# Order of the first loads: the tokens alone, the large weights behind them, the third layer's weights as a load of their own

### What does this kernel compute?

```python
for l in range(6):                                   # attention stack, all in 128 x 128 per batch
    h = layernorm(x, gamma[l], beta[l])
    q, k, v = split(h @ w_qkv[l], 3)
    q, k = softmax(q, axis=1), softmax(k, axis=2)
    out = einsum('bic,bij->bjc', q, einsum('bic,bjc->bij', k, v))
    x = out @ w_out[l] + b_out[l] + x
x = layernorm(x0 + x)
x = layernorm(x + decoder(context, x))               # 16 heads, self, cross, feed-forward of 512
x = layernorm(x + layernorm(x + relu(x @ w1 + b1) @ w2 + b2))
```

### Which lines change?

SyncE waits until `own` has landed before it issues anything else. The weights of layers 2 to 5, one load before, become layer 2 alone, with a semaphore of its own, and layers 3 to 5, and the context is issued between them. ScalarE sums the weights of layers 2 to 5 in the half-steps 2, 4, 6 and 8 in place of 2, 3, 4 and 5. TensorE waits for the semaphore that fits the layer.

```diff
 def sync_program(sp, m, s, a):
     sp.dma_start(m.own[:, :], a.own).then_inc(s.own_in, 16)
+    sp.wait_ge(s.own_in, 16)
     sp.dma_start(m.w_layer[:, 1, :], a.w_layer[:, 1, :]).then_inc(s.w_second_in, 16)
-    sp.dma_start(m.w_layer[:, 2:, :], a.w_layer[:, 2:, :]).then_inc(s.w_layers_in, 16)
+    sp.dma_start(m.w_layer[:, 2, :], a.w_layer[:, 2, :]).then_inc(s.w_third_in, 16)
     sp.dma_start(m.context[:, :, :], a.context).then_inc(s.context_in, 16)
+    sp.dma_start(m.w_layer[:, 3:, :], a.w_layer[:, 3:, :]).then_inc(s.w_layers_in, 16)
     sp.dma_start(m.w_att[:, :, :], a.w_att).then_inc(s.w_att_in, 16)
...
         if k == 1:
             act.wait_ge(s.w_second_in, 16)
             weight_centers(1)
-        if 2 <= k < DEPTH:
-            act.wait_ge(s.w_layers_in, 16)
-            weight_centers(k)
+        if k % 2 == 0 and 2 <= k < 2 * DEPTH - 2:
+            act.wait_ge(s.w_third_in if k == 2 else s.w_layers_in, 16)
+            weight_centers(k // 2 + 1)
         context(*first)
...
     def features(b, l):
         pe.wait_ge(s.xn_ready[b], l + 1)
         transpose(b, 1, m.xn[b][:, :], s.T_done[b])
-        pe.wait_ge((s.w_first_in, s.w_second_in)[l] if l < 2 else s.w_layers_in, 16)
+        pe.wait_ge((s.w_first_in, s.w_second_in, s.w_third_in)[l] if l < 3 else s.w_layers_in, 16)
```

More of the change, by code:

```diff
@@ L162, in by_batch @@
         return [[ctx.enter_context(nc.semaphore(f"{name}_{b}")) for b in range(B)] for name in names.split()]
-    (s.own_in, s.context_in, s.rows_in, s.b_out_in, s.w_first_in, s.w_second_in, s.w_layers_in) = single(
-        "own_in context_in rows_in b_out_in w_first_in w_second_in w_layers_in")
+    (s.own_in, s.context_in, s.rows_in, s.b_out_in, s.w_first_in, s.w_second_in, s.w_third_in, s.w_layers_in) = single(
+        "own_in context_in rows_in b_out_in w_first_in w_second_in w_third_in w_layers_in")
     (s.w_att_in, s.w1_in, s.w2_in, s.stored) = single(
```

### What did one profiled run look like?

One profiled execution on the slowest core, in us unless ns is written; L12 is line 12 of the kernel. 1 busy time (PEld: TensorE's weight loads), 2 busy tenths in 40 slices (PEclk: granted clock), 3 DMA queues, 4 the chain that ended last, 5 costly groups with the idle time before them and its releaser, 6 DMA issues.

```text
span 105.8 us, 1976 instructions; the slowest of 8 cores (104.6 to 105.8 us)
## 1 busy us (share of the span) xinstructions
PE 84.5 (80%) x651; PEld 62.1 (59%) x651; DVE 60.7 (57%) x213; ACT 61.3 (58%) x217; POOL 33.4 (32%) x89
## 2 busy tenths in 40 slices
PE   5986988988889888896797976887795789798820
PEld 3765875667757666574276534635544569497710
DVE  1065666676666765765196358538728905527672
ACT  3215557676576654753079549939949983454510
POOL 7773343420235324642500002301300501642510
PEclk9999999999999999999999999999999999999997
DMA  1988898000000000000000000000000000000001
GB/s 17 252 246 289 282 258 280 28 3 3 0 0 0 0 0 0 0 6 0 0 0 0 6 0 0 3 0 3 6 0 0 0 0 6 0 0 0 0 0 50
DMA packets 1606, 4.60 MB, mean 43 GB/s; under 512 B 182, under 2 KB 700, under 8 KB 1468
## 3 DMA queue, kind: packets, MB, share of 16 engines
q1 hardware_dynamic: 1440, 4.21, 13.7%
q10 hardware_dynamic: 156, 0.27, 1.1%
HBM read 4.34 MB, written 0.13 MB: 42 GB/s over the span
## 4 chain that ended last, share of the span: by engine, by line
PE 48%; DVE 23%; ACT 14%; issue 5%; DMA 4%; POOL 4%; DVEq 0%; POOLq 0%
PE psum L798 16%; PE psum L795 7%; ACT prob L719 6%; ACT ek L628 5%; PE psum L842 5%; DVE hT L416 4%; PE psum L948 4%; PE psum L967 4%; DMA own<-in_own 4%; DVE nkmax L421 3%; POOL rstd L337 3%; DVE negmax L507 3%; PE psum L1011 3%; DVE stats L492 2%; PE psum L954 2%
## 5 line engine op out<-in xcount | busy, mean ns | idle before, releaser
L719 ACT ACTIVATE prob<-psum,negmax 128x128 f32<-128x128 f32 x64 | 17.4, 423 | 9.0 <-DVE negmax L507 9.0
L507 DVE TENSOR_REDUCE negmax<-psum 128x4 f32<-128x512 f32 x16 | 10.3, 676 | 10.4 <-PE psum L948 10.4
L337 POOL TENSOR_TENSOR rstd<-mv,minus_half 128x1 f32<-128x1 f32 x9 | 5.0, 552 | 34.1 <-DVE mv L494 34.1
L267 POOL TENSOR_TENSOR rstd<-var,minus_half 128x1 f32<-128x1 f32 x12 | 6.6, 550 | 23.0 <-DVE var L392 23.0
L803 PE MATMUL psum<-fill 128*128 128x256 bf16 x77 | 11.9, 310 | 1.2 <-DVE fill L374 1.2
L628 ACT ACTIVATE ek<-psum,nkmax 128x128 f32<-128x128 f32 x12 | 4.4, 368 | 12.7 <-DVE nkmax L421 12.7
L954 PE MATMUL psum<-ident,prob 128*128 128x128 f32 x64 | 9.9, 278 | 1.1 <-ACT prob L719 0.7
L803 PEld LDWEIGHTS psum<-fill 128*128 128x128 bf16 x77 | 8.5, 112 | 3.7 <-DVE fill L374 1.2
L954 PEld LDWEIGHTS psum<-ident,prob 128*128 128x128 f32 x64 | 7.2, 141 | 2.5 <-ACT prob L719 2.5
L416 DVE TENSOR_SCALAR hT<-psum,own 128x128 f32<-128x128 f32 x12 | 4.9, 409 | 5.6 <-PE psum L795 5.6
L798 PE MATMUL psum<-w_layer,hT 128*128 128x128 f32 x24 | 5.9, 326 | 2.7 <-DVE hT L416 2.7
(11 more groups left out here) (130 smaller groups left out, 196.7 us busy)
## 6 DMA issues: line engine op xcount, KB each, us to landing
w_layer<-in_w_layer SPq DMA_DIRECT2D x1, 1024.0 KB, 8.9
w<-in_w SPq DMA_DIRECT2D x2, 512.0 KB, 15.1
row<-in_rows SPq DMA_DIRECT2D x1, 896.0 KB, 13.6
w_att<-in_w_att SPq DMA_DIRECT2D x1, 512.0 KB, 11.1
w_layer<-in_w_layer ACTq DMA_DIRECT2D x1, 256.0 KB, 4.6
w_layer<-in_w_layer SPq DMA_DIRECT2D x1, 256.0 KB, 6.0
own<-in_own SPq DMA_DIRECT2D x1, 144.0 KB, 4.3
context<-in_context SPq DMA_DIRECT2D x1, 128.0 KB, 9.6
```

Of the source, the lines that this page charges most:

```text
L267: pool.tensor_tensor(m.rstd[b][:, :], m.var[b][:, 1:2], m.minus_half[:, :], ALU.pow).then_inc(s.rstd_done[b], 1)
L337: pool.tensor_tensor(m.rstd2[b][:, :], m.mv[b][:, 1:2], m.minus_half[:, :], ALU.pow).then_inc(s.rstd2_done[b], 1)
L507: dve.tensor_reduce(m.negmax[b][:, HS * r:HS * r + HS], m.banks[b][:, r, :].rearrange("p (j n) -> p j n", j=HS), AX.X, ALU.max, negate=Tru ...
L719: last = act.activation(m.prob[b][:, h, :], m.banks[b][:, r, P * j:P * j + P], ACT.Exp, bias=m.negmax[b][:, h:h + 1])
```

### How fast was the old version?

| what | value |
|---|---|
| time, median of 3 runs | 107.88 us (107.26 to 108.54) |
| profiled execution's own time | 107.62 us |
| its span, slowest of 8 cores | 105.8 us (104.6 to 105.8) |
| PE busy | 84.5 us (80%) |
| VectorE busy | 60.7 us (57%) |
| ScalarE busy | 61.3 us (58%) |
| GpSimd busy | 33.4 us (32%) |
| moved by DMA | 4.60 MB |
| chain that ended last: PE, DVE, ACT | 48%, 23%, 14% |
| chain that ended last: `own` load | 4% |

### Faster or slower?

Faster: a run takes 0.64% less time than it did.

The changed kernel takes 107.44 us (median of 22 runs, 106.94 to 108.34), against 108.31 us (107.26 to 109.89, 22 runs) before. The ratio is 0.9936, 95% interval 0.9913 to 0.9958, which is 0.69 us of 108.31 (0.0064 x 108.31). The chip has a second, slower state, and the ratios leave out the executions in it, so a ratio is not the quotient of the two medians.

A forecast was written before the change was run, and what follows sets the result against it. The prediction took the start as the bound: token blocks landing 4.3 us after issue, beside 4 MB of weights. The first transpose moving by about 0.7 us gave 107.88 - 0.7 = 107.2 us, range 106.4 to 107.9.

The forecast's parts named there:

- Time gained at the head stays gained: From the token landing one chain runs through statistics, rstd, transpose and twelve half-steps, so an earlier start should last to the end.
- The tokens land near 3.6 us, 1.4 us earlier: Token load at the start: with other loads of its queue held back, landing near 3.6 us in place of 5.06.
- GpSimd's constants hold the first rstd: At the first rstd: GpSimd is busy with constants until 4.87 us; rstd started at 5.84, so at most 0.97 us gained.
- The warm-up products end at 6.16 us, which leaves 0.7 us: On TensorE: 28 warm-up products' weight loads end at 6.16 us; first transpose, at 6.89, can move by about 0.7 us.
- The sum, 0.7 us: Whole kernel: the gain equals the first transpose's possible move, about 0.7 us, so 107.88 - 0.7 = 107.2 us.
- Later loads arrive in time: Second layer's weights, issued near 3.7 us, land by 9.7, read at 10.5; third layer's and context follow with half-steps to spare.
- The danger that the prediction named: Tokens hardly earlier, second layer's weights land at 11 us or later, TensorE and ScalarE wait in half-step two; about 108.6 us.
- The moved weight sums cost nothing: On ScalarE: the weight sums are spread over other half-steps, in time it spent waiting; no cost was put on them.

### Why was the prediction right, and which step missed?

**The cause.** The gain, 107.44 against 108.31 us at a ratio of 0.9936 (0.9913 to 0.9958), comes from the wait behind the token load. With the wait alone put into the kernel before, the ratio was 0.9945 and 0.9935 in two runs; with the split, the new order and the moved weight sums but no wait it was 0.9959, not told apart from 1, and 1.0014. Loads issued right behind the tokens delay their landing: without the wait VectorE's first work on the tokens began after 4.3 us on 18 of 32 profiled cores, the latest at 6.26 us, and with it on 5 of 32, the latest at 5.12 us. Since the latest of eight cores sets the time, it is the late landings that count: the slowest core's span averaged 106.3 us over 60 executions without the wait and 105.7 over 44 with it, and it was 106.2 us or more in 40 of the 60 and in 5 of the 44.

**Time gained at the head stays gained: held.** The prediction said that one chain runs from the tokens to the end. From the second exponential (near 12 us) to the last instruction every core took 93.4 to 93.6 us, with the change and without it. So the start of the chain sets a core's span, and the slowest start sets the kernel's time.

**The tokens land near 3.6 us, 1.4 us earlier: this step missed.** In the profile with the change it held on the best cores (VectorE began at 3.66 us on core 4), not on the one that counts. Core 2, with the latest tokens, still began at 5.01 us, against 5.09 in the profile of before. The prediction took the slowest core's value of one execution for the load's usual time, and the best case for the time after. What the wait brings is 0.4 us on the median core (4.41 us without it, 4.00 with it) and fewer late landings. The core's own later loads on that queue cannot be behind the rest of the lateness: on core 2 SyncE issued none before 5.01 us. Of the tokens' sixteen parts on that core half had landed by 3.46 us, fourteen by 3.69, and the last two at 4.68 and 4.99, while the core's DMA engines were nearly idle from 4 us on. Those stretches of core 2 (window, length, granted clock, DMA share, GB/s):

```profile
3.00:4.00 1.00, 1.00 0.57 146
4.00:5.00 1.00, 1.00 0.06 23
5.00:6.00 1.00, 1.00 0.09 6
```

Why these parts came late stays open. The weights of layer 0, on ScalarE's queue, were late on this core too (ScalarE could read them at 5.28 us, on core 4 at 3.99), and the other cores issued their large loads from 3.65 us of their own spans on.

**GpSimd's constants hold the first rstd (its first step on the tokens) until 4.87 us: held.** On no core with the change did it begin before 4.85 us, even with the tokens there at 3.66.

**The warm-up products end at 6.16 us, which leaves 0.7 us: the mechanism held, the number was one core's.** The first transpose stands behind 28 warm-up products, multiplications of zeros, in TensorE's program, and these end where the clock's rise lets them. On core 4 with the change, they started about 213 ns apart to the last and took 6.12 us; on core 2 the pace changed from 213 to 109 ns at 5.3 us, and they took 5.25 us. The two paces are those of 1.2 and 2.4 GHz: in the kernel before with fewer warm-up products the same product started every 213 ns in a stretch with a granted clock of 0.50, and every 109 ns in one of 1.00. So the first transpose could stand as late as 7.12 us with the tokens there at 3.66. With 16 products ahead of the tokens in place of 24, seven of eight cores began it by 5.96 us, and the ratio to before was 0.9875 (0.9822 to 0.9927).

The Trainium skill, "TensorE: Matmul & The Clock Gate", section "What's actually happening", says that the clock's rise is not tied to a count of matmuls and that its point varies from run to run. The trace agrees, here from core to core of one execution: the pace doubled behind 20 products on core 2, and on core 4 not within 28.

**The sum, 0.7 us: near the measured 0.69 us, in part by luck.** It was read from one core of one of the faster executions. Put in spans it was 105.8 - 0.7 = 105.1 us; the average of the slowest core went from 106.3 to 105.8 us. So both ends stood too low, by 0.5 and 0.7 us, and the two errors nearly cancel. Before the change the tokens are usually later on the slowest core than in that profile, and after it the products, or a late landing that is left, hold some core longer than 6.16 us.

**Later loads arrive in time: held.** The danger that the prediction named was late tokens, layer 1's weights issued near 5 us and landed at 11 or later. Its first half came true on core 2 of the profile with the change: they were issued at 5.01 us. But they landed at 8.23, 3.2 us behind their issue, and ScalarE read them at 11.12; on that core no engine waited in the first 20 us for any load but the tokens and layer 0's weights. With the wait alone, and so the 1 MB load of layers 2 to 5 right behind them, they landed at 9.90 and 10.26 us on the core with the latest tokens of either profile, and were read at 11.08 and 11.15. Whether the split is what kept the larger margin was not tried. **The moved weight sums cost nothing: held**, by the same 93.4 to 93.6 us.

**Could the order of the queue have protected the tokens?** They are the first load of their queue, before and after. The Trainium skill, "DMA: Bandwidth & Descriptors", section "Queues, rings and completion order", says that each DMA engine consumes a ring's descriptors in order, but that a later one may finish its write before an earlier one. What the runs show is that being first in the queue did not protect the load: VectorE's first work on it began at 4.41 us on the median core with the loads right behind it, and at 4.00 us with the wait. Whether later descriptors overtook earlier ones, no run here shows. Whether the core's own later loads delay the tokens, or those of the seven other cores, which issue the same loads at the same time, was not tried and stays open.

### What carries over to other kernels?

Where a small load gates the whole chain, hold back the large loads until it has landed, if the first of them is not needed until well after: here it was read at 11.12 us and landed at 8.23. The new order and the split added nothing to the time that these runs can show. Judge such a load by its spread over all cores, not by the slowest core of one profile, since the kernel's time follows the latest core. And when the load becomes early, look at what was sized to cover it: the same 8 warm-up products that held the first transpose back on some cores once the tokens were early saved 1.7% (ratio 1.017, 1.0093 to 1.0247, without them) while they came late.

### What did the runs show that was not expected?

- A load of 144 KB with the queue to itself still had a tail: fourteen of its sixteen parts in by 3.69 us, the last at 4.99 us, with 23 GB/s moving on that core from 4 to 5 us.
- In the kernel before with 16 warm-up products, a TensorE that worked 0.61 us of three was then granted 0.50 of its clock from 8.63 to 15.46 us, at a cost of about 2.0 us on that core, by estimate.
- The granted clock of core 4 after reads 1.000 for the whole span, while its 28 warm-up products started 213 ns apart, the pace of 1.2 GHz. The trace's first record of that clock begins at 7.13 us on core 4, and at 5.34 us on core 2; the views print 1.00 ahead of it, with no record there. So before that point the pace of equal products tells the clock, and the granted clock does not.
